# Two graph layers on one core: first and last pairs written out as their own lists of calls, weights loaded by halves, waits for constants moved

## What was changed

1. `run` no longer emits a hardware loop: the steps 1 to 14 are emitted one after another with constant numbers. The prelude, step 0 and the first layer of pair 1 become one list per engine (`start`); step 15 and the finish become another (`last`). The order of calls inside a step changes as well.
2. The four weights are loaded, split and used by halves, into four staging buffers (`keep`, `x1`, `p_f`, `h2`), W_lang first; all remainders of weights are made by VectorE (GpSimd made two of them before). `adj_ext` is staged in `k_f`.
3. The waits for all constants at the top of ScalarE and TensorE go; each constant has its own semaphore, which is awaited at its first use. The gate and sigma scalars are loaded and worked out during step 0.

```diff
-        ae_f = h2[:, 0, :, 0:CE]
+        ae_f = k_f[:].rearrange("p b t n -> p (b t n)")[:, 0:CB * CE].rearrange("p (t n) -> p t n", t=CB)
+        w_dram = (w_v, w_o_t, w_lang, w_grav)
+        w_f = (keep..., x1..., p_f[:], h2...)
+        w_hi, w_lo = (z_hi, v_hi, ht_hi, tg_hi), (z_lo, v_lo, ht_lo, tg_lo)
-        def run(eng, start, step, finish):
+        def run(start, step, last):
             start()
-            step(0, False, True, True)
-            with eng.Fori(1, PAIRS - 2) as i:
-                step(i, True, True, True)
-            step(PAIRS - 2, True, True, False)
-            step(PAIRS - 1, True, False, False)
-            finish()
+            for i in range(1, PAIRS - 1):
+                step(i, i < PAIRS - 2)
+            last()
...
# SyncE, start
+                load(0, 0)
+                load_weight(2, 0)
+                load_weight(2, 1)
+                load_ae()
+                load(0, 1)
+                load_weight(1, 0)
+                load_bm()
+                load_weight(0, 0)
+                load_weight(0, 1)
+                load_weight(1, 1)
+                load_weight(3, 1)
+                load_adj()
+                load_weight(3, 0)
...
# ScalarE
-            act.wait_ge(s_const, 16 * 5)
-            copy(ae_hi[:], ae_f).then_inc(s_ae, 1)
+                weight_high(2, 0)
+                weight_high(2, 1)
+                ae_high()
+                h_make(0, 0)
...
# TensorE, start
+                ml_block(0)
+                ml_block(1)
                 adj_h(0, 0, 0)
                 adj_h(0, 0, 1)
                 adj_h(0, 0, 2)
                 adj_h(0, 0, 3)
                 q_row(0, 0)
+                ml_block(2)
+                v_to_row(0, 0)
+                ml_block(3)
                 wov_block(0)
                 wov_block(1)
...
                 mg_block(0)
                 mg_block(1)
+                total(0, 1)
+                rz_to_row(0, 1)
+                attend(-1, 0, 1, 0, False)
+                attend(-1, 0, 1, 1, False)
+                adj_h(1, 0, 0)
                 mg_block(2)
                 mg_block(3)
-                total(0, 1)
-                attend(-1, 0, 1, 0, False)
-                rz_to_row(0, 1)
-                attend(-1, 0, 1, 1, False)
-                pe.wait_ge(s_tglo, 4)
+                adj_h(1, 0, 1)
+                adj_h(1, 0, 2)
+                adj_h(1, 0, 3)
+                h2_transpose(0, 0, False)
...
# TensorE, last
+                z_grav(PAIRS - 1, 2)
+                z_grav(PAIRS - 1, 3)
+                other_lang(PAIRS - 1, 1)
+                gram_grav(PAIRS - 1, 0)
+                rows_of(PAIRS - 1)
                 other_grav(PAIRS - 1, 0)
+                gram_grav(PAIRS - 1, 1)
+                v_block(PAIRS - 1, 3)
                 other_grav(PAIRS - 1, 1)
                 k_transpose(PAIRS - 1, 0)
                 mix(PAIRS - 1, 0, 4 * PAIRS, False)
                 k_transpose(PAIRS - 1, 1)
                 mix(PAIRS - 1, 1, 4 * PAIRS, False)
...
# TensorE, step: one new wait in k_transpose(i, 0)
+                else:
+                    pe.wait_ge(s_dist, 2 * i + 2)
```

More of the change, by code:

```diff
@@ L240, in start, with load_ae @@
-            def start():
[L241 to L246, removed]
-                p = i + 1
[L248 to L255, removed]
+            def load_ae():
+                sp.dma_start(ae_f, adj_ext.rearrange("(t p) n -> p t n", p=128)).then_inc(s_aef, 16)
@@ L256, in finish, with step, last @@
+            def step(i, ahead):
+                p = i + 1
+                store(i - 1, 0)
+                if ahead:
+                    ahead_load(p + 1, 0)
+                store(i - 1, 1)
+                if ahead:
+                    ahead_load(p + 1, 1)
+            def last():
+                store(PAIRS - 2, 0)
+                store(PAIRS - 2, 1)
                 store(PAIRS - 1, 0)
                 store(PAIRS - 1, 1)
-            run(sp, start, step, finish)
+            run(start, step, last)
@@ new lines, in start, with step @@
+                norm_scale(0, 1, 1)
+                h_low(1, 1)
+                norm_scale(1, 1, 0)
+                p_total(1, 1)
+                norm_scale(0, 2, 0)
+                inverse_norm(0, 0)
+                h_low(2, 0)
+                norm_scale(1, 1, 1)
+                inverse_norm(0, 1)
+            def step(i, ahead):
+                p = i + 1
+                mask_scaled(i - 1, 0)
+                mask_scaled(i - 1, 1)
+                p_total(p, 0)
+                norm_scale(0, p, 1)
+                h_low(p, 1)
@@ L349, in finish, with last @@
+                norm_scale(1, p, 1)
+                inverse_norm(i, 1)
+            def last():
+                mask_scaled(PAIRS - 2, 0)
+                mask_scaled(PAIRS - 2, 1)
+                inverse_norm(PAIRS - 1, 0)
+                inverse_norm(PAIRS - 1, 1)
                 mask_scaled(PAIRS - 1, 0)
                 mask_scaled(PAIRS - 1, 1)
[L352 to L355, removed]
@@ L356, in _ @@
-            h_low(0, 0)
-            run(pool, start, step, finish)
+            run(start, step, last)
         @block.scalar
@@ L420, in ht_high @@
                 act.wait_ge(s_ht, 4 * i + f + 1)
-                if isinstance(i, int) and i == 0:
+                if i == 0:
                     act.wait_ge(s_ml, 4)
@@ L429, in z_high @@
                 act.wait_ge(s_z, 4 * i + j + 1)
+                if i == 0 and kind == 0:
+                    act.wait_ge(s_wov, 4)
                 if kind == 0:
@@ L545, in start @@
+                h_make(1, 0)
+                keep_copy(0, 0)
+                rz_rows(0, 1)
+                h2_make(0, 0)
                 tg_high(0)
                 tg_high(1)
-                rz_rows(0, 1)
-                h_make(1, 0)
-                h2_make(0, 0)
                 tg_high(2)
                 tg_high(3)
+                ha_high(1, 0, 0)
+                ha_high(1, 0, 1)
                 h2_make(0, 1)
-            def step(i, late, l0, ahead):
+                ht_high(0, 0)
@@ new lines, in start @@
+                ht_high(0, 1)
+                ht_high(0, 2)
+                ha_high(1, 0, 2)
+                columns(1, 0)
+                ht_high(0, 3)
+                v_rows(1, 0)
+                ha_high(1, 0, 3)
+                gate_exps()
+                z_high(0, 0, 0, s_zl)
+                p_high(1, 0, 0)
+                p_high(1, 0, 1)
+                p_high(1, 0, 2)
+                p_high(1, 0, 3)
+                h_make(1, 1)
+                v_high(0, 0, False)
+                z_high(0, 0, 1, s_zl)
@@ new lines, in start @@
+                rz_rows(1, 0)
+                z_high(0, 0, 2, s_zl)
+                ha_high(1, 1, 0)
+                z_high(0, 0, 3, s_zl)
+                ha_high(1, 1, 1)
+                columns(1, 1)
+                v_rows(1, 1)
+                p_high(1, 1, 0)
+                ha_high(1, 1, 2)
+                v_high(0, 1, False)
+                p_high(1, 1, 1)
+                p_high(1, 1, 2)
+                half_lang(0, 0)
+                v_high(0, 2, False)
+                z_high(0, 1, 0, s_zg)
@@ new lines, in start, with step @@
+                ha_high(1, 1, 3)
+                p_high(1, 1, 3)
+                half_lang(0, 1)
+                z_high(0, 1, 1, s_zg)
+                keep_copy(0, 1)
+                z_high(0, 1, 2, s_zg)
+                h2_make(1, 0)
+                z_high(0, 1, 3, s_zg)
+                rz_rows(1, 1)
+                h_make(2, 0)
+                half_grav(0, 0)
+                h2_make(1, 1)
+                v_high(0, 3, False)
+                half_grav(0, 1)
+            def step(i, ahead):
@@ L623, in step, with last @@
+                z_high(i, 1, 1, s_zg)
+                z_high(i, 1, 2, s_zg)
                 z_high(i, 1, 3, s_zg)
-                v_high(i, 3, late)
-                if l0:
-                    h2_make(p, 0)
+                rz_rows(p, 1)
+                v_high(i, 3, True)
+                h2_make(p, 0)
+                h2_make(p, 1)
                 half_grav(i, 0)
-                if l0:
-                    h2_make(p, 1)
                 half_grav(i, 1)
-            def finish():
+            def last():
+                row_copy(PAIRS - 2)
+                ht_high(PAIRS - 1, 0)
+                ht_high(PAIRS - 1, 1)
+                ht_high(PAIRS - 1, 2)
+                ht_high(PAIRS - 1, 3)
+                exponentials(PAIRS - 2, 0)
+                k_scaled(PAIRS - 2, 0)
+                z_high(PAIRS - 1, 0, 0, s_zl)
+                kt_high(PAIRS - 2, 0)
+                z_high(PAIRS - 1, 0, 1, s_zl)
+                z_high(PAIRS - 1, 0, 2, s_zl)
+                exponentials(PAIRS - 2, 1)
+                v_high(PAIRS - 1, 0, True)
+                k_scaled(PAIRS - 2, 1)
+                z_high(PAIRS - 1, 0, 3, s_zl)
+                kt_high(PAIRS - 2, 1)
+                v_high(PAIRS - 1, 1, True)
```

(267 more changed lines are left out.)

588 lines of the change are left out of this document (256 added, 332 removed).

## The computation

```python
h = relu(layernorm(x))
q, k = wq . h, wk . h                                   # one number per column each
att = softmax(leaky_relu(q[None, :] + k[:, None]))      # 512 x 512
x = x + relu(adj @ (h @ att.T) + bm)                    # wm is adj
h = relu(layernorm(x))
z_l, z_g, v = h @ W_lang.T, h @ W_grav.T, h @ W_V.T
A_l = relu(zn_l @ zn_l.T) without diagonal              # zn_l: rows of z_l over their norms
A_g = exp(-d2(z_g) / (2 sigma^2)) without diagonal
K = w * rownorm(A_l * adj) + (1 - w) * rownorm(A_g * adj)
x = x + (K @ v) @ W_O.T
```

## The kernel as it stood

| what | us |
|---|---|
| median of 3 runs | 1167.43 (1167.33 to 1169.34) |
| the profiled execution | 1167.44 |
| its span in the profile | 1165.7 |
| TensorE (PE) busy | 1120.7 (96%) |
| VectorE (DVE) busy | 924.9 (79%) |
| ScalarE (ACT) busy | 591.4 (51%) |
| GpSimd (POOL) busy | 334.7 (29%) |
| mean granted TensorE clock | 0.987 of full |

### Profiler output for the unedited kernel

The page is one execution under the profiler, slowest core; times in us unless marked ns, Lnnn a source line. Parts: engine busy times, 40 slices in busy tenths (PEclk is TensorE's granted clock), DMA queues, the critical chain, the costliest instruction groups (busy, mean ns, idle before and its releaser), DMA issues.

```text
span 1165.7 us, 21358 instructions
## 1 busy us (share of the span) xinstructions
PE 1120.7 (96%) x6576; PEld 979.2 (84%) x6576; DVE 924.9 (79%) x2747; ACT 591.4 (51%) x1162; POOL 334.7 (29%) x369
## 2 busy tenths in 40 slices
PE   3979999999999999999999999999999999999994
PEld 2868888888888888888888888888888888888783
DVE  5677788878878887887888788788878878887644
ACT  4444554645455464545546454644645465463432
POOL 3322422412242241324224132323313232331201
PEclk8989999999999999999999999999999999999997
DMA  5010001100010100010010000101000010100000
GB/s 203 4 35 19 19 19 37 36 36 18 36 36 18 39 33 36 18 36 36 18 48 24 36 18 36 36 18 54 18 36 18 36 36 18 54 19 19 1 37 36
DMA packets 20522, 38.74 MB, mean 33 GB/s; under 512 B 1424, under 2 KB 2064, under 8 KB 20496
## 3 DMA queue, kind: packets, MB, share of 16 engines
q1 hardware_dynamic: 20496, 38.41, 9.3%
HBM read 21.63 MB, written 16.78 MB: 33 GB/s over the span
## 4 chain that ended last, share of the span: by engine, by line
PE 90%; DVE 5%; issue 2%; ACT 1%; DMA 0%; SPq 0%; POOL 0%; DVEq 0%; POOLq 0%; ACTq 0%
PE bank L648 27%; PE bank L650 27%; PE bank L649 27%; PE bank L654 3%; DVE ht_lo L974 3%; PE bank L781 2%; PE bank L705 2%; PE bank L807 1%; PE bank L722 1%; DVE hab L1009 1%; DMA sig<-log_sigma_dram 0%; DVE qk L1008 0%; DVE bn L987 0%; DVE v_lo L974 0%; DVE g_g L1129 0%
## 5 line engine op out<-in xcount | busy, mean ns | idle before, releaser
L277 POOL TENSOR_TENSOR rstd<-var,minus_half 128x2 f32<-128x2 f32 x64 | 59.3, 927 | 456.0 <-DVE var L1001 456.0
L648 PE MATMUL bank<-ht_hi,z_hi 128*128 128x256 f32 x512 | 146.1, 285 | 0.0
L649 PE MATMUL bank<-ht_lo,z_hi 128*128 128x256 f32 x512 | 144.8, 283 | 0.0
L650 PE MATMUL bank<-ht_hi,z_lo 128*128 128x256 f32 x512 | 144.7, 283 | 0.0
L362 ACT ACTIVATE z_hi<-bank 128x512 fp32r<-128x512 f32 x128 | 75.7, 592 | 112.0 <-PE bank L650 112.0
L974 DVE TENSOR_TENSOR z_lo<-bank,z_hi 128x512 fp32r<-128x512 f32 x128 | 86.7, 688 | 48.6 <-ACT z_hi L362 48.6
L648 PE MATMUL bank<-p_hi,ha_hi 128*128 128x512 f32 x256 | 104.5, 408 | 0.0
L648 PE MATMUL bank<-wov_hi,ht_hi 128*128 128x512 f32 x256 | 103.2, 403 | 0.0
L650 PE MATMUL bank<-wov_hi,ht_lo 128*128 128x512 f32 x256 | 100.8, 394 | 0.0
L650 PE MATMUL bank<-p_hi,ha_lo 128*128 128x512 f32 x256 | 100.3, 392 | 0.0
L649 PE MATMUL bank<-wov_lo,ht_hi 128*128 128x512 f32 x256 | 100.1, 391 | 0.0
(11 more groups left out here) (166 smaller groups left out, 3171.7 us busy)
## 6 DMA issues: line engine op xcount, KB each, us to landing
x_in<-x_dram SPq DMA_DIRECT2D x32, 512.0 KB, 3.5
out_dram<-keep SPq DMA_DIRECT2D x32, 512.0 KB, 2.8
keep<-w_v_dram SPq DMA_DIRECT2D x1, 1024.0 KB, 8.2
x<-w_o_t_dram SPq DMA_DIRECT2D x1, 1024.0 KB, 10.4
p_f<-w_lang_dram SPq DMA_DIRECT2D x1, 1024.0 KB, 12.5
keep<-w_grav_dram SPq DMA_DIRECT2D x1, 1024.0 KB, 5.4
h<-adj_ext_dram SPq DMA_DIRECT2D x1, 258.0 KB, 3.9
adjz<-adj_dram SPq DMA_DIRECT2D x1, 256.0 KB, 4.3
```

What stands on the lines that cost most here:

```text
L277: pool.tensor_tensor(rstd[:, j], var[:, j], minus_half[:], ALU.pow).then_inc(s_rstd[layer], 1)
L648: pe.matmul(o, a_hi, b_hi, start=first, stop=False)
L649: pe.matmul(o, a_hi, b_lo, start=False, stop=False)
L650: return pe.matmul(o, a_lo, b_hi, start=False, stop=last)
```

## Measured

The edit saved 1.4% of the run time.

| | before | after |
|---|---|---|
| median, us | 1167.95 (1167.33 to 1169.34) | 1152.32 (1151.26 to 1153.32) |
| span of the profiled execution, us | 1165.7 | 1150.5 |
| mean granted TensorE clock | 0.987 | 0.997 |

The ratio is 0.9864 with a 95% interval of 0.9847 to 0.9881: the changed kernel takes 15.6 us less. The forecast was 1145 us with a range of 1136 to 1159. One of the ten executions of the kernel that only has its loop written out took 1880 us at a mean granted clock of 0.557; it is left out of that kernel's ratio, and its cause is not known.

A forecast was written before the change was run, and what follows sets the result against it. TensorE was taken to bound the kernel, with gains only at the two ends: 7 us first work, 7 us second hole, 1 us small holes, 7 us end, 22 us in sum, so 1145 us, between 1136 and 1159.

The forecast's parts named there:

- TensorE sets the time, and only its idle time at the two ends can be won: Whole kernel: TensorE busy 259.66 of 260 us in looped steps, so only the ends of its 45 us idle can be won.
- The start, forecast at 15 us in all: Prelude and step 0: gains of 7 us, 7 us and 1 us from earlier first work, a filled hole and small holes.
- the first 40 us for 7 us: Start: W_lang lands right behind the first sample, unbroken work begins at about 12 us; 7 us gained.
- the hole after 70 us for another 7 with its clock: Start: W_grav blocks and pair 1's first layer fill the 6.5 us wait for h_lo, clock stays up; 7 us gained.
- the small holes of step 0 for 1: Step 0: its small holes are filled, for 1 us gained.
- The second term: Start, second hole: the rest of the wait for h_lo is filled and the clock no longer falls; 7 us gained.
- The clock no longer falls: Start, second hole: with the wait for h_lo filled, TensorE's clock stays up; part of that 7 us gain.
- half-clock work that the forecast left at the very start: Start: some half-clock work and a hole or two remain after about 12 us, within the first 7 us term.
- The end, forecast at 7 us: Finish: sample 0's chain starts earlier, the 7.0 us wait for k_f shrinks, its mix runs at full clock; 7 us gained.
- The middle steps, forecast at nothing: Looped steps: a new order of calls gives nothing, and emitting steps one by one costs nothing.
- a rival at 2 us a step: 14 middle steps: new order opens about 2 us each, 28 us lost against 22 gained, 1173 us; chance of slower 0.06.

## Afterwards

### Why the prediction was right, and where its terms were off

The change takes 15.6 us from 1167.95 us (ratio 0.9864, 0.9847 to 0.9881). The main cause is the start. With the new start alone, and every later list in the old order, the kernel took 1154.84 us beside 1167.62 us before, 12.8 us less. The new lists for the last step and the finish bring 4.7 us more (1150.11 us with both). The new order inside the 14 steps between costs 2.2 us of that again (1152.32 us with all three). Writing the hardware loop out moves nothing (1167.61 us, ratio 0.9997).

**TensorE sets the time, and only its idle time at the two ends can be won.** Right. In the middle steps it was busy for 859 of 860 us before and for 857 of 860 after, and everything that was won came ahead of the end of step 0 or after the end of step 14. Of what was won, 3.2 us are no idle time: TensorE's own work at the two ends got shorter at a higher clock, which the forecast named too.

**The start, forecast at 15 us in all.** It gave 13.5 us up to TensorE's last matmuls of step 0 (141.06 us before, 127.51 after), in two parts. The first matmul starts 3.8 us sooner (13.56 us before, 9.77 after), because W_lang is second in the queue of loads and lands at 7.4 us, and its rounding and its remainder take 2.3 us. Here single profiles differ: the old start had its first matmul at 13.56 and 14.95 us, the new one between 9.77 and 10.26. From the first matmul on it takes 117.7 us instead of 127.5, 9.8 us less, for the same 632 matmuls. The windows of that stretch, before and after:

```profile
13.56:141.06 127.50, 114.05 (x632) 99.69 (x633) 93.53 (x240) 61.00 (x120) 43.88 (x42) 0.93 0.11 36
```

```profile
9.77:127.51 117.74, 112.33 (x632) 97.31 (x633) 93.81 (x251) 61.22 (x127) 35.33 (x36) 0.99 0.14 45
```

TensorE's idle time falls from 13.45 to 5.41 us, which is 8.0 us, and its own work from 114.05 to 112.33 us, which is 1.7 us, as the granted clock rises from 0.93 to 0.99.

The two parts come apart when the new lists run with the loads in the old order. Then the first matmul came at 20.85 us, 7.3 us later than before the change, yet from there to the end of step 0 it took 118.5 us, 0.8 us more than in the changed kernel. So the new lists fill the holes whatever lands first, and the order of the loads decides when they start: that kernel took 1164.08 us, 11.8 us more than the whole change. The early landing under the old lists, the halves of the weights and the waits moved to first use were not run alone.

The forecast took the first 40 us for 7 us, the hole after 70 us for another 7 with its clock, and the small holes of step 0 for 1. In the first 40 us the idle time fell by 7.7 us, to 11.5, where the forecast had 12. From 80 us on it fell by 1.2 us. The second term was mis-sized: from 40 to 80 us the idle time fell only from 6.6 to 3.7 us. The first layer of pair 1 does fill the long wait, but TensorE then waits for two results of VectorE (hab 0.7 us, ht_lo 0.7 us) and for one of ScalarE (the exponentials of the key scores as columns, 1.2 us), which ScalarE started as soon as VectorE's result for it was there. VectorE is busy for 4.96 of 5 us at that place.

**"The clock no longer falls" between 60 and 80 us.** Wrong. The granted clock of that stretch is 0.91 where it had been 0.87. The windows of the changed kernel show both the thin stretch and the fall behind it:

```profile
65.00:70.00 5.00, 3.17 (x24) 2.70 (x25) 4.96 (x21) 4.46 (x13) 0.44 (x2) 1.00 0.06 11
70.00:75.00 5.00, 4.29 (x14) 3.29 (x15) 4.63 (x15) 1.41 (x5) 0.63 (x1) 0.66 0.02 5
```

The matmuls of 512 columns that follow start 0.43 us apart up to 74.4 us, and 0.23 us apart from 75 us on. These are the two levels, 1.2 and 2.4 GHz. The Trainium skill, "TensorE: Matmul & The Clock Gate", section "Wait — 56ns, not 53.3ns?", gives 426.7 ns from start to start at 512 columns for the lower level, and the trace agrees. For the upper one it gives 215.7 ns, and the trace shows about 230 ns; here the measurement decides. The half-clock work that the forecast left at the very start did stay: the matmuls from 10.4 to 12.9 us start 0.43 us apart as well, though the clock of 1.00 in the row of the first 20 us doesn't show it.

**The end, forecast at 7 us.** The mechanism was right and the size too large. With sample 0's kernel matrix started ahead of the last Gram block and the last v_block, the 7.0 us wait for k_f is gone, and from TensorE's last matmuls of step 14 to the end of the span it takes 70.7 us instead of 76.3, so 5.6 us less. New waits take back 2.5 us of the 7.0: for z_lo (1.0 us), for the second half of g_g on VectorE (0.9), and 0.6 more for g_g of ScalarE. Behind the wait for k_f the mix of sample 0 used to run all its 12 matmuls at 0.43 us. Now only the first six are 0.43 us apart; the wait of 1.5 us ahead of them was there before too. TensorE's own work in this stretch fell by 1.5 us and its idle time by 4.1. The last sample's own chain (transpose, rounding, remainder, mix, output, store) is no shorter: 9.3 us before and 9.6 after.

**The middle steps, forecast at nothing.** This is the step that failed most. The forecast named the danger, a new order that opens waits, but priced it only as a rival at 2 us a step. It came true at 0.23 us a step: the stretch from the end of step 0 to the end of step 14 went from 948.4 to 952.3 us, where the sum had 0. With the old order in these steps it was 949.0 us, with the wait that the change adds in k_transpose in place. So 3.3 of the 3.9 us are the order of calls; the other 0.6 us stayed with the old order too, and their cause is open. In the new order TensorE waits for ht_lo, the remainders of the transposed second layer's input, once in every middle step (0.23 us), because the block adj_h(p, 0, 1), which lay behind the second other_grav and covered VectorE's work on them, now comes ahead of it. That block also covers a row copy of ScalarE. Put back alone it moved the wait there (0.36 us a step, 1153.81 us); with the row copy first as well, VectorE's ha_low was late, the fourth adj_h block waited 0.3 us for VectorE in every step, and the kernel took 1156.95 us. The cost of the whole order is shown; the one wait that remains in it has the size of that cost, but no run took it away without opening another.

In sum, the forecast had -15, 0 and -7 us for the three stretches, and they came to -13.5, +3.9 and -5.6 us. Two gains were over-counted by 1.5 and 1.4 us, and the middle loss was left out.

### What to carry to other kernels

In a kernel whose middle is bound by one engine, look at when that engine gets its first work and whether its first list can go on from there; the operand that this list needs first belongs at the head of the load queue. Here a delay of the landing passed to the end in full (11.1 us of landing, 11.8 us of time). A full engine with no waits has an order worth keeping: reordering 14 steps to no visible purpose lost 2.2 us, and putting one or two calls back made it worse, since one block covered waits for two other engines at once. A mark for cutting a span belongs on the engine that sets the time: ScalarE's copy moved by 0.6 us within its own list and hid as much of the loss. When a forecast sums idle time that is to be filled, take off what the supplier of the filling can't deliver: here VectorE was itself busy for 4.96 of 5 us in the middle of the filling.

### What the runs showed of the hardware that was not expected

TensorE's clock fell behind a stretch without a long gap. Between 65 and 70 us TensorE was busy for 3.17 us of 5, mostly with small transposes, and its longest wait up to the fall was 1.2 us; the next matmuls, from 71.3 us on, ran at the lower level.

With the loop written out alone, what the instruction queues moved rose from 0.33 MB to 1.25 MB, in a program whose TensorE hardly ever waits. The time stayed within 0.1% and the period at 67.75 us.
